# Pooled attention with a mixture of experts: the denominators of pair 1 on ACT's DMA queue, and all steps in a new order

## What was changed

The four steps of pair 1's trip round DRAM ("sums_out", "sums_in", "parts_out", "parts_in") leave the sync engine's list and stand in ACT's list, with the same waits and the same transfers. All lists are written anew with the steps in another order; the loop bodies keep their steps, counted from another point, with a few of them in other places. In TensorE's list ("oproj", 1) stood behind ("second", 1, 1), and stands behind ("second", 0, 3). In VectorE's list ("invert", 1) stood behind ("top", 2, 6), and stands behind ("top", 2, 4).

```diff
 ORDER_PE = [
...
-    ("rows", 1), ("second", 0, 0), ("first", 0, 2), ("first", 0, 3), ("resize", 3), ("back", 2), ("second", 0, 1),
-    ("second", 0, 2), ("centre2", 3), ("first", 1, 0), ("first", 1, 1), ("rows", 2), ("first", 1, 2), ("second", 0, 3),
-    ("first", 1, 3), ("open", 1), ("second", 1, 0), ("second", 1, 1), ("oproj", 1), ("back", 3), ("resize", 4),
...
+    ("centre2", 2), ("first", 0, 1), ("rows", 1), ("second", 0, 0), ("first", 0, 2), ("resize", 3), ("first", 0, 3),
+    ("back", 2), ("second", 0, 1), ("second", 0, 2), ("first", 1, 0), ("centre2", 3), ("first", 1, 1), ("rows", 2),
+    ("first", 1, 2), ("second", 0, 3), ("oproj", 1), ("first", 1, 3), ("open", 1), ("second", 1, 0), ("second", 1, 1),
+    ("resize", 4), ("back", 3), ("first", 2, 0), ("centre2", 4), ("second", 1, 2), ("second", 1, 3), ("rows", 3),
...
 ORDER_ACT = [
...
-    ("tanh", 1), ("pair", 1), ("tokens", 1), ("gelu", 0, 0), ("square2", 2), ("gelu", 0, 1), ("gelu", 0, 2),
-    ("shares", 1), ("gelu", 0, 3), ("gelu", 0, 4), ("gelu", 0, 5), ("tokens", 2), ("tanh", 2), ("gelu", 0, 6),
...
+    ("tanh", 1), ("sums_out", 1), ("pair", 1), ("tokens", 1), ("gelu", 0, 0), ("gelu", 0, 1), ("square2", 2),
+    ("sums_in", 1), ("gelu", 0, 2), ("shares", 1), ("gelu", 0, 3), ("parts_out", 1), ("gelu", 0, 4), ("gelu", 0, 5),
+    ("parts_in", 1), ("tokens", 2), ("tanh", 2), ("pair", 2), ("gelu", 0, 6), ("gelu", 0, 7), ("gelu", 1, 0),
...
 ORDER_DVE = [
...
-    ("scale_tokens", 2, 0), ("top", 2, 5), ("top", 2, 6), ("invert", 1), ("scale_tokens", 2, 1), ("top", 2, 7),
...
+    ("top", 2, 2), ("top", 2, 3), ("top", 2, 4), ("invert", 1), ("top", 2, 5), ("weigh", 0, 3), ("top", 2, 6),
...
 ORDER_SP = [
-    ("store", 0), ("spread", 0, 0), ("spread", 0, 1), ("sums_out", 1), ("spread", 0, 2), ("sums_in", 1), ("store", 1),
-    ("spread", 0, 3), ("spread", 1, 0), ("parts_out", 1), ("spread", 1, 1), ("spread", 1, 2), ("parts_in", 1),
...
+    ("store", 0), ("spread", 0, 0), ("spread", 0, 1), ("spread", 0, 2), ("store", 1), ("spread", 0, 3),
+    ("spread", 1, 0), ("spread", 1, 1), ("spread", 1, 2), ("store", 2), ("spread", 1, 3), ("spread", 2, 0),
...
 BODY_PE = [
-    ("second", 2, 0), ("resize", 5), ("back", 4), ("first", 2, 3), ("first", 3, 0), ("centre2", 5), ("rows", 4),
-    ("second", 2, 1), ("second", 2, 2), ("second", 2, 3), ("first", 3, 1), ("first", 3, 2), ("open", 3),
+    ("first", 2, 2), ("open", 2), ("second", 2, 0), ("resize", 5), ("back", 4), ("first", 2, 3), ("centre2", 5),
+    ("first", 3, 0), ("rows", 4), ("second", 2, 1), ("second", 2, 2), ("second", 2, 3), ("first", 3, 1),
 ]
...
@@ (ACT's list of steps, stage 1)
+                elif s[0] == "sums_out":
+
+                    act.wait_ge(osum_ready, 2 * PAIRS)
+                    act.dma_start(sums_dram, osum[HD:HD + 97:32, :, :].rearrange("p b n -> p (b n)")
+                                 ).then_inc(sums_out, 16)
+                elif s[0] == "sums_in":
+
+                    act.wait_ge(sums_out, 16)
+                    act.dma_start(sums[:, 0, :], sums_dram.rearrange("j (r n) -> (j r) n", r=32)
+                                 ).then_inc(sums_in, 16)
+                elif s[0] == "parts_out":
+
+                    act.wait_ge(sums_inverted, 1)
+                    act.dma_start(parts_dram.rearrange("j (r n) -> (j r) n", r=32), sums[:, 1, :]
+                                 ).then_inc(parts_out, 16)
+                elif s[0] == "parts_in":
+
+                    act.wait_ge(parts_out, 16)
+                    act.wait_ge(dlog_ready, 2)
+                    for j in range(4):
+                        act.dma_start(den[32 * j:32 * j + 32, :, :].rearrange("p b n -> p (b n)"),
+                                     parts_dram[j, :].partition_broadcast(32)).then_inc(parts_in, 16)
...
@@ (the sync engine's list of steps)
-                    elif s[0] == "sums_out":
...
-                    elif s[0] == "parts_in":
...
```

More of the change, by code:

```diff
@@ L144 @@
[L144 to L148, removed]
@@ L154 @@
[L154 to L158, removed]
@@ L164 @@
[L164 to L168, removed]
+    ("center", 0, 5), ("normalize", 0, 1), ("center", 0, 6), ("normalize", 0, 2), ("normalize", 0, 3),
@@ new lines @@
+    ("normalize", 0, 4), ("normalize", 0, 5), ("center", 1, 0), ("normalize", 0, 6), ("center", 1, 1),
+    ("center", 1, 2), ("conv", 0, 0), ("center", 1, 3), ("center", 1, 4), ("conv", 0, 1), ("normalize", 1, 0),
+    ("gcen", 0), ("center", 1, 5), ("gvar", 0), ("normalize", 1, 1), ("normalize", 1, 2), ("center", 1, 6),
+    ("proj", 0), ("value", 0), ("normalize", 1, 3), ("sel", 0, 0), ("normalize", 1, 4), ("score", 0, 0, 0),
+    ("score", 0, 0, 1), ("normalize", 1, 5), ("normalize", 1, 6), ("score", 0, 0, 2), ("sel", 0, 1),
@@ new lines @@
+    ("score", 0, 0, 3), ("score", 0, 0, 4), ("score", 0, 0, 5), ("score", 0, 0, 6), ("score", 0, 0, 7),
+    ("score", 0, 1, 0), ("shift", 0, 0), ("score", 0, 1, 1), ("score", 0, 1, 2), ("exp", 0, 0, 0), ("exp", 0, 0, 1),
+    ("score", 0, 1, 3), ("exp", 0, 0, 2), ("exp", 0, 0, 3), ("score", 0, 1, 4), ("score", 0, 1, 5), ("exp", 0, 0, 4),
+    ("exp", 0, 0, 5), ("score", 0, 1, 6), ("score", 0, 1, 7), ("exp", 0, 0, 6), ("exp", 0, 0, 7), ("conv", 1, 0),
+    ("shift", 0, 1), ("conv", 1, 1), ("gcen", 1), ("exp", 0, 1, 0), ("exp", 0, 1, 1), ("gvar", 1), ("exp", 0, 1, 2),
@@ new lines @@
+    ("pv", 0, 0, 0), ("pv", 0, 0, 1), ("exp", 0, 1, 3), ("exp", 0, 1, 4), ("proj", 1), ("value", 1), ("exp", 0, 1, 5),
+    ("exp", 0, 1, 6), ("sel", 1, 0), ("exp", 0, 1, 7), ("score", 1, 0, 0), ("score", 1, 0, 1), ("pv", 0, 1, 0),
+    ("pv", 0, 1, 1), ("score", 1, 0, 2), ("sel", 1, 1), ("score", 1, 0, 3), ("score", 1, 0, 4), ("router", 0, 0),
+    ("score", 1, 0, 5), ("score", 1, 0, 6), ("score", 1, 0, 7), ("oproj", 0), ("shift", 1, 0), ("score", 1, 1, 0),
+    ("score", 1, 1, 1), ("exp", 1, 0, 0), ("exp", 1, 0, 1), ("score", 1, 1, 2), ("score", 1, 1, 3), ("exp", 1, 0, 2),
@@ new lines @@
+    ("exp", 1, 0, 3), ("score", 1, 1, 4), ("score", 1, 1, 5), ("exp", 1, 0, 4), ("exp", 1, 0, 5), ("score", 1, 1, 6),
+    ("score", 1, 1, 7), ("resize", 0), ("shift", 1, 1), ("exp", 1, 0, 6), ("exp", 1, 0, 7), ("centre2", 0),
+    ("exp", 1, 1, 0), ("exp", 1, 1, 1), ("exp", 1, 1, 2), ("exp", 1, 1, 3), ("pv", 1, 0, 0), ("pv", 1, 0, 1),
+    ("resize", 1), ("back", 0), ("exp", 1, 1, 4), ("rows", 0), ("centre2", 1), ("resize", 2), ("exp", 1, 1, 5),
+    ("exp", 1, 1, 6), ("exp", 1, 1, 7), ("open", 0), ("pv", 1, 1, 0), ("pv", 1, 1, 1), ("back", 1), ("first", 0, 0),
@@ new lines @@
+    ("centre2", 2), ("first", 0, 1), ("rows", 1), ("second", 0, 0), ("first", 0, 2), ("resize", 3), ("first", 0, 3),
+    ("back", 2), ("second", 0, 1), ("second", 0, 2), ("first", 1, 0), ("centre2", 3), ("first", 1, 1), ("rows", 2),
+    ("first", 1, 2), ("second", 0, 3), ("oproj", 1), ("first", 1, 3), ("open", 1), ("second", 1, 0), ("second", 1, 1),
+    ("resize", 4), ("back", 3), ("first", 2, 0), ("centre2", 4), ("second", 1, 2), ("second", 1, 3), ("rows", 3),
+    ("first", 2, 1), ("first", 2, 2), ("open", 2), ("resize", 5), ("second", 2, 0), ("second", 2, 1), ("back", 4),
@@ L169 @@
+    ("first", 2, 3), ("centre2", 5), ("first", 3, 0), ("second", 2, 2), ("rows", 4), ("second", 2, 3), ("first", 3, 1),
+    ("first", 3, 2), ("open", 3), ("resize", 6), ("second", 3, 0), ("second", 3, 1), ("back", 5), ("first", 3, 3),
+    ("centre2", 6), ("first", 4, 0), ("rows", 5), ("second", 3, 2), ("second", 3, 3), ("first", 4, 1),
 ]
 ORDER_ACT = [
-    ("sq", 0, 0), ("sq", 0, 1), ("stat", 0, 0), ("stat", 0, 1), ("sq", 0, 2), ("stat", 0, 2), ("sq", 0, 3),
-    ("sq", 0, 4), ("stat", 0, 3), ("stat", 0, 4), ("sq", 0, 5), ("sq", 0, 6), ("stat", 0, 5), ("stat", 0, 6),
@@ L173 @@
[L173 to L177, removed]
+    ("sq", 0, 0), ("stat", 0, 0), ("sq", 0, 1), ("sq", 0, 2), ("stat", 0, 1), ("sq", 0, 3), ("stat", 0, 2),
@@ new lines @@
+    ("sq", 0, 4), ("stat", 0, 3), ("stat", 0, 4), ("sq", 0, 5), ("stat", 0, 5), ("sq", 0, 6), ("stat", 0, 6),
+    ("sq", 1, 0), ("evac", 0), ("small_plane", 0, 0), ("stat", 1, 0), ("small_plane", 0, 1), ("sq", 1, 1),
+    ("small_plane", 0, 2), ("small_plane", 0, 3), ("stat", 1, 1), ("small_plane", 0, 4), ("small_plane", 0, 5),
+    ("sq", 1, 2), ("sq", 1, 3), ("stat", 1, 2), ("small_plane", 0, 6), ("small_plane", 0, 7), ("small_plane", 0, 8),
+    ("sq", 1, 4), ("gsq", 0), ("stat", 1, 3), ("stat", 1, 4), ("sq", 1, 5), ("grs", 0), ("stat", 1, 5), ("split", 0),
@@ L190 @@
[L190 to L194, removed]
+    ("prob", 1, 0, 6), ("prob", 1, 0, 7), ("square2", 0), ("prob", 1, 1, 0), ("share_exp", 0), ("prob", 1, 1, 1),
@@ new lines @@
+    ("gelu", 1, 1), ("square2", 3), ("gelu", 1, 2), ("shares", 2), ("gelu", 1, 3), ("gelu", 1, 4), ("gelu", 1, 5),
+    ("gelu", 1, 6), ("tanh", 3), ("pair", 3), ("gelu", 1, 7), ("tokens", 3), ("gelu", 2, 0), ("square2", 4),
+    ("gelu", 2, 1), ("shares", 3), ("gelu", 2, 2), ("gelu", 2, 3), ("gelu", 2, 4), ("gelu", 2, 5), ("tokens", 4),
```

(71 more changed lines are left out.)

118 lines of the change are left out of this document (27 added, 91 removed).

## The program it belongs to

```python
x = x + conv(_ln_c(x))
t = to_tokens(x);  t = t + moe(_ln_t(t))          # t: 3136 tokens of 64 channels per image
return from_tokens(t)

# conv(x): pooled attention
q = adaptive_avg_pool2d(x, 16, 16);  q = layernorm(q + dwconv3x3(q)) @ qw.T      # 8 heads of 8
p = [pool(x, n) + dwconv3x3(...) for n in (11, 8, 6, 4)];  k, v = layernorm(concat(p)) @ kvw.T
o = softmax(q @ k.T * SCALE) @ v                  # 256 queries, 237 keys
o = o @ projw.T + projb
return jax.image.resize(o, (b, c, 56, 56), method='bilinear')

# moe(tokens): 8 experts, each computed for every token, the best two are summed
probs = softmax(tokens @ router_w.T);  rw, re = top_k(probs, 2);  rw = rw / sum(rw)
out = tokens + sum_e combine[:, e] * (gelu(tokens @ w1[e] + b1[e]) @ w2[e] + b2[e])
```

## Where the time went without the edit

| | |
|---|---|
| timed runs | 260.77 and 282.17 us (median 271.47) |
| profiled execution | 260.75 us, span of its slowest core 259.0 us |
| spans of the 8 cores | 253.0 to 259.0 us |
| TensorE (PE) busy | 238.4 us, 92% of the span |
| VectorE (DVE), ScalarE (ACT), GpSimd (POOL) busy | 183.7, 149.3, 98.3 us |
| in the last chain | PE 71%, issue 9%, DVE 6%, POOL 6%, ACT 5%, DMA 2% |
| 150 to 240 us, the loop | PE busy 89.77 of 90 us, granted clock 1.00 |
| store of an output chunk, 224 KB | 2.2 us from issue to landing |

### Profiler output for the unedited kernel

The page is one execution under the profiler, slowest core; times in us unless marked ns, Lnnn a source line. Parts: engine busy times, 40 slices in busy tenths (PEclk is TensorE's granted clock), DMA queues, the critical chain, the costliest instruction groups (busy, mean ns, idle before and its releaser), DMA issues.

```text
span 259.0 us, 4825 instructions; the slowest of 8 cores (253.0 to 259.0 us)
## 1 busy us (share of the span) xinstructions
PE 238.4 (92%) x1488; PEld 148.5 (57%) x1488; DVE 183.7 (71%) x460; ACT 149.3 (58%) x342; POOL 98.3 (38%) x202
## 2 busy tenths in 40 slices
...
GB/s 133 230 326 298 227 5 0 0 3 0 0 3 0 0 3 0 6 206 65 218 183 250 38 213 102 194 283 155 177 286 266 116 270 283 124 267 266 177 354 148
...
## 3 DMA queue, kind: packets, MB, share of 16 engines
...
## 4 chain that ended last, share of the span: by engine, by line
PE 71%; issue 9%; DVE 6%; POOL 6%; ACT 5%; DMA 2%; SPq 0%; POOLq 0%; DVEq 0%; ACTq 0%
PE ps L1282 16%; PE ps L1301 15%; PE ps L659 5%; PE ps L559 4%; PE ps L630 4%; PE ps L1228 4%; PE ps L748 3%; PE ps L1254 3%; PE ps L566 3%; PE ps L605 3%; PE ps L812 3%; PE ps L1264 2%; POOL rstd L1456 2%; PE ps L1239 2%; DMA misc<-in_k_misc 2%
## 5 line engine op out<-in xcount | busy, mean ns | idle before, releaser
L1353 ACT ACTIVATE ps<-ps,b 128x448 f32<-128x448 f32 x112 | 62.4, 604 | 29.3 <-PE ps L1282 29.3
L1282 PE MATMUL ps<-us,w 64*128 64x448 f32 x224 | 56.3, 586 | 0.4 <-DVE prob L1438 0.4
L1301 PE MATMUL ps<-prob,w 128*64 128x448 f32 x224 | 50.3, 553 | 0.0
L1438 DVE TENSOR_TENSOR prob<-ps,early 128x448 f32<-128x448 f32 x56 | 32.6, 617 | 8.9 <-ACT ps L1353 8.6
L1438 DVE TENSOR_TENSOR prob<-ps,prob 128x448 f32<-128x448 f32 x56 | 32.5, 617 | 5.6 <-ACT ps L1353 5.3
L1282 PEld LDWEIGHTS ps<-us,w 64*128 64x128 f32 x224 | 22.0, 191 | 21.7 <-issue 18.0
L926 ACT ACTIVATE prob<-ps 119x512 f32<-119x512 f32 (+1 forms) x32 | 17.5, 598 | 21.8 <-PE ps L566 21.7
L1301 PEld LDWEIGHTS ps<-prob,w 128*64 128x64 f32 x224 | 14.2, 136 | 23.5 <-issue 17.9
L1127 DVE TENSOR_REDUCE negmax<-ps 128x2 f32<-128x474 f32 x32 | 19.7, 645 | 6.4 <-PE ps L559 6.1
L1456 POOL TENSOR_TENSOR rstd<-varr,misc 112x8 f32<-112x8 f32 x14 | 23.1, 1650 | 1.1
L605 PE MATMUL ps<-center,xp 128*112 128x128 f32 x112 | 16.2, 298 | 5.1 <-DMA center<-in_k_center 4.1
...
...
...
## 6 DMA issues: line engine op xcount, KB each, us to landing
early<-rows SPq DMA_DIRECT2D x28, 448.0 KB, 5.7
prob<-rows SPq DMA_DIRECT2D x28, 448.0 KB, 5.4
...
den<-parts_rows SPq DMA_DIRECT2D x4, 128.0 KB, 4.7
...
```

Of the source, the lines that this page charges most:

```text
L1282: pe.matmul(bank(P_Z[u % 4], 128, CHUNK), w1[r, 128 * e:128 * e + 128], us[r, c % RING, :], start=True, stop=True).then_inc(z_ready, 1)
L1301: pe.matmul(ps[C * b:C * b + C, P_Y, 0:CHUNK], w2[:, e, :], hidc[:, u % HIDC, :], start=False, stop=(e == EPAIRS - 1), skip_group_check=Tr ...
L1353: act.activation(z, z, ACT.Gelu, bias=b1[:, u // 2:u // 2 + 1]).then_inc(hid_ready, 1)
L1438: dve.tensor_tensor(hidc[:, u % HIDC, :], bank(P_Z[u % 4], 128, CHUNK), weights[c % 2][:, u, :], ALU.mult).then_inc(hidc_ready, 1)
```

## Timing with the edit

The edit cost 2.9% of the run time.

The changed kernel is slower: 268.2 us (median of 11 runs, 266.72 to 270.91) against 261.43 us (median of 10 runs of the kernel before); the ratio is 1.0288, with a 95% interval of 1.0251 to 1.0325. Some executions are disturbed on one die (four cores) and take longer; every ratio, and every row of a trace, here is of undisturbed ones, so the 282.17 us among the times before plays no part. The spans of the cores went from 253.0 to 259.0 us up to 259.0 to 266.9 us.

The account below looks back on a forecast made before the run. It took TensorE, 92% busy, as the bound, except where pair 1's projection waits for denominators. Of at most 3.1 + 3.4 = 6.5 us there, about 3 us gained from 260.75 us gave 257.8 us, range 253.5 to 263.

Parts of the forecast that it names:

- ACT standing still for the landings: Behind the trip: late gelu steps give TensorE two new holes of about 2 us, each with half clock; about 265 us.
- The trip is 6.5 us shorter on ACT's queue: Pair 1's denominator trip: landings of some 2.2 us each, no longer behind the 448 KB spreads, save 1.3 + 2.7 + 2.5 us.
- The projection moves up by 3 us, which takes back half of the gain: Pair 1's projection comes about 3 us of TensorE work earlier, taking back half of what the shorter trip gives.
- ACT waits in its own order and spends about 4 us issuing: At pair 1's trip: ACT waits in order for each landing and spends about 4 us issuing, set against the gain.
- the likeliest case: Whole kernel: the hole before the projection shrinks, about 3 us gained of 6.5, for 257.8 us; within 2% had chance 0.62.
- In the head the new orders may move the half-clock stretches by a microsecond or two either way: Head of the kernel: the new orders shift half-clock stretches by a microsecond or two, faster or slower.
- The loop is full and keeps its work, so its new placement is worth nothing: The 90 us loop: TensorE is full at clock 1.00 with the same work, so the new placement gains nothing.

## Afterwards

### Why the prediction was wrong

It forecast 257.8 us, range 253.5 to 263, with "slower by over 2%" at 0.11; the change cost 2.9% (ratio 1.0288, 1.0251 to 1.0325). The rival that it named, ACT standing still for the landings, was one part of what happened.

**The main cause.** The denominators of pair 1 (those of its softmax, which go out to DRAM and come back broadcast before the attention's output is projected) come back as late as before, and TensorE now needs them, or ACT, sooner. From the end of the last denominators' copy to the multiplication on GpSimd the mean core took 18.3 us before and 18.1 after. The projection that uses them was moved ahead of a first-layer step, an opening and two second-layer steps, and ACT, which feeds those steps, stands still during the trip (4.95 us in one piece on the slowest core). TensorE gets a hole of 0.3 to 2.3 us at the copy of the tokens that ACT makes late, and on six of the eight cores one of 2.1 to 4.3 us at the projection; one of the two has 6.8 to 17 us of half clock behind it. On the slowest core that was 2.1 us of idle and then 17 us at a granted clock of 0.50, 10.6 us lost in all, where the slowest core of the kernel before lost 6.5.

With both undone, the projection put back and the trip back on the sync engine, and all other new orders kept, the stretch from the last denominators to the last second-layer matmul took 137.9 us, against 142.4 in the changed kernel and 138.5 before. Over all kernels run it was 142.4 us or more in the four with the projection early, whoever issued the trip (142.4 to 143.4), and 137.0 to 138.5 in the three with the projection late and the trip on the sync engine. The 3.9 us that the change added there are the larger part of the 7.0 us by which the mean core got later; 2.5 are the head, and 0.6 had come about before the last pooling matmul.

**The trip is 6.5 us shorter on ACT's queue: this step failed.** It took the long landings (3.5, 4.9 and 4.7 us) for a wait behind the 448 KB spreads on the same queue, and put 2.2 us for each. (The 4.7 us are the median of the four broadcasts; all four together had taken 7.0 us on that core.) The trip took 18.1 us instead of 18.3. On ACT's queue the three landings were 2.3, 4.6 and 4.2 us on the slowest core, where the spreads ran at the same time on the other queue (three of them issued from 126.77 us, 0.4 us behind the inverted rows, and the DMA engines full at 424 GB/s in the hole). On the mean of the cores the broadcasts were issued 1.8 us sooner (10.2 us behind the last copy instead of 12.0), and took as much longer: from the first's issue to the multiplication 7.9 us instead of 6.3. That goes with the 448 KB spreads under way when they were issued, over all kernels run: with three, the last broadcast landed 7.6 to 8.4 us behind the first's issue (7.8 in the changed kernel), with two, 5.3 to 7.0 (6.2 before), and with one, when ACT issued in the old orders, 4.6. So the broadcasts' landings went by what else was moving, and ACT's queue had both the shortest and the longest. No run held the orders fixed and took the spreads away, so this rests on comparing the traces. The Trainium skill, "DMA: Bandwidth & Descriptors", section "Issuing engines are not separate DMA queues", says that DMAs of different engines end up on the same 16 DMA engines and interleave; the runs here agree, as the broadcasts on a queue of their own took 7.8 us beside three spreads on the other.

**The projection moves up by 3 us, which takes back half of the gain: right in size, wrong in what it was set against.** There was no gain to take back, so it was all loss, and the half clock came on top: from 115 to 152 us the mean core lost 5.4 us idle and 4.7 us to half clock, where it had lost 2.1 and 1.7. With the trip back on the sync engine and the projection left early, TensorE waited 4.6 to 7.8 us for it, and the kernel took 1.0221 of the time before (1.0119 to 1.0322). With the projection late as well, the wait was 1.0 us at most, and the medians were 264.96 and, for the kernel before, 260.67 us (1.016). Putting the projection back alone, with the trip still on ACT, gave 1.0194 (1.0101 to 1.0287).

**ACT waits in its own order and spends about 4 us issuing: named, and not priced in the likeliest case.** In the old orders, with only the trip given to ACT, the kernel took 1.022 of the time before (1.0107 to 1.0333): ACT stood still for 7.11 us in front of one token copy, and TensorE waited 4.4 to 6.8 us for the token copies over the cores. The wait for the inverted rows' landing was the larger part of the standstill (5.3 of these 7.11 us, and 3.2 of 4.95 in the changed kernel), and the issue of the four broadcasts, 1.75 us, the smaller. The Trainium skill, "DMA: Bandwidth & Descriptors", section "Issuing engines are not separate DMA queues", says that issuing from several engines only saves issue time on the sequencer; here the sync engine had that time to spare, and ACT, with TensorE waiting for its copy, had not. The two costs, of the early projection and of the standstill, do not add up: with the broadcasts issued three steps later on ACT, the token copy came nearly on time (0.9 us at most), but the kernel took 1.0301 (1.022 to 1.0382), as TensorE then waited at the projection and at a first-layer matmul behind a late gelu. A hole at one place hides the one behind it.

**In the head the new orders may move the half-clock stretches by a microsecond or two either way: mis-sized.** They cost 2.5 us. With the new orders up to the end of pair 1's attention in front of the old rest, the kernel took 1.0106 of the time before (1.0037 to 1.0175), and the stretch from the last pooling matmul to the last denominators' copy went from 67.8 to 70.2 us. Over all kernels run the means of this stretch never overlapped: 67.6 to 68.0 us in the three with the old head, 68.5 to 71.1 in the six with the new one. In the trace, VectorE now has more of pair 1's convolution between the row maxima of pair 0, TensorE waits for those (2.2 to 3.2 us over the cores of the changed kernel, instead of 1.5 to 2.1) and once more for ACT's copy of the queries (1.0 us), and from 45 to 70 us it runs at a mean clock of 0.69 instead of 0.76, which with its idle time makes 9.4 us lost against 7.3. From 70 to 115 us the two kernels lose alike (17.7 and 17.9). Which of the moved steps does it was not tried.

**The loop is full and keeps its work, so its new placement is worth nothing: right.** From 170 to 230 us TensorE runs at clock 1.00 on all cores of both traces, and is busy all the time but for 1.0 us on one core before. With the projection late, the trip on the sync engine and the new loop, the stretch behind the attention was as long as before within 0.6 us.

What stays open: how the 3.9 us behind the attention split between the early projection and ACT's standstill. Undoing the first alone gave back 1.8 us of the mean, undoing the second alone gave nothing (143.4 against 142.4), undoing both gave 4.5. The intervals of the ratios of the experiments are about 1% wide on each side, so the split rests on the traces, one execution each. By the medians, undoing both brought the ratio from 1.029 to 1.016, and the new head alone cost 1.011; what makes the remaining 0.5%, if it is there, is not known.
